# A fused graph and feed-forward kernel: gate matmuls among the last output matmuls, mean transposes and projection moved up

**Trace summary.** How to read it: one execution, slowest core, us unless ns; L and a number is a source line. 1 busy time by engine, 2 the same in 40 slices (tenths; PEclk the granted TensorE clock), 3 DMA queues, 4 the chain that set the end, 5 groups by cost and what they waited for, 6 DMA issues and landing times.

```text
span 2598.1 us, 75112 instructions
## 1 busy us (share of the span) xinstructions
PE 2299.6 (89%) x28615; PEld 1806.1 (70%) x28615; DVE 1828.9 (70%) x4877; ACT 1368.6 (53%) x2931; POOL 1152.8 (44%) x917
## 2 busy tenths in 40 slices
PE   4747787589999999999999999778879999999999
PEld 1534565368888788788788888677756767677776
DVE  8857464468778888688887777688866555655564
ACT  1536676567777777877667776100013333433333
POOL 0746677577777677777666677200000000000000
PEclk6878898799999999999999999899979999999999
DMA  2333333356666566566666666577731111111110
GB/s 68 95 101 111 114 117 120 102 162 191 182 188 181 178 187 183 166 191 195 186 186 198 188 203 182 159 197 196 198 112 37 37 55 37 56 37 50 43 37 33
DMA packets 256190, 341.47 MB, mean 131 GB/s; under 512 B 41292, under 2 KB 228749, under 8 KB 255019
## 3 DMA queue, kind: packets, MB, share of 16 engines
q1 hardware_dynamic: 206372, 225.31, 31.1%
q0 software_dynamic: 49344, 110.52, 12.3%
q10 hardware_dynamic: 117, 0.85, 0.1%
HBM read 197.25 MB, written 179.83 MB: 145 GB/s over the span
## 4 chain that ended last, share of the span: by engine, by line
PE 67%; DVE 11%; DMA 8%; ACT 5%; issue 5%; DVEq 2%; POOL 2%; SPq 0%; POOLq 0%; ACTq 0%
PE bank L635 15%; PE moved L605 10%; PE bank L718 8%; DMA table<-arena 7%; PE moved L731 6%; PE bank L591 5%; PE bank L609 4%; ACT arena L1357 4%; PE bank L726 2%; DVE sums L1029 2%; PE bank L801 2%; DVEq L1022 2%; PE moved L766 2%; PE bank L682 2%; POOL table L1546 2%
## 5 line engine op out<-in xcount | busy, mean ns | idle before, releaser
L1546 POOL DMA_INDIRECT table<-arena x832 | 1077.2, 1295 | 506.6 <-issue 254.5
L1363 ACT ACTIVATE arena<-moved 128x588 bf16<-128x588 f32 x832 | 547.2, 658 | 189.0 <-DMA table<-arena 130.6
L605 PE MATMUL moved<-arena 128*128 128x196 bf16 x4992 | 603.4, 257 | 2.8 <-ACT arena L1363 2.2
L605 PEld LDWEIGHTS moved<-arena 128*128 128x128 f16 x4992 | 459.7, 99 | 98.0 <-issue 11.2
L1357 ACT ACTIVATE arena<-bank 128x512 f32<-128x512 f32 x624 | 373.4, 598 | 284.2 <-PE bank L591 233.5
L1115 DVE TENSOR_TENSOR arena<-arena 128x3072 f16<-128x3072 f16 x208 | 365.2, 1756 | 175.5 <-PE moved L605 174.2
L1029 DVE TENSOR_TENSOR sums<-sums,bank 128x130 f32 x912 | 264.1, 290 | 235.9 <-PE bank L635 103.9
L1556 POOL TENSOR_TENSOR arena<-arena 128x4 f32<-128x4 f32 (+1 forms) x25 | 24.9, 995 | 897.4 <-DVE arena L1274 897.4
L635 PE MATMUL bank<-arena 128*128 128x65 bf16 x8208 | 310.0, 194 | 42.4 <-DVE arena L1015 42.4
L635 PE MATMUL bank<-arena,w_all 128*128 128x65 bf16 x8208 | 309.0, 193 | 26.3 <-DVE w_all L1015 26.3
L635 PEld LDWEIGHTS bank<-arena 128*128 128x128 bf16 x8208 | 287.9, 98 | 50.0 <-DVE arena L1015 49.9
(11 more groups left out here) (230 smaller groups left out, 3107.0 us busy)
## 6 DMA issues: line engine op xcount, KB each, us to landing
arena<-table SPq DMA_DIRECT2D x304, 441.0 KB
arena<-in_attr SPq DMA_DIRECT2D x208, 128.0 KB
table<-arena POOLq DMA_INDIRECT x832
x_ln<-arena SPq DMA_DIRECT2D x98, 128.0 KB
arena<-in_x SPq DMA_DIRECT2D x97, 128.0 KB
arena<-x_ln SPq DMA_DIRECT2D x24, 512.0 KB, 4.9
out_rows<-arena SPq DMA_DIRECT2D x24, 512.0 KB, 3.3
fused_node<-arena SPq DMA_DIRECT2D x98, 32.0 KB
```

The costliest lines, as they stand in the source:

```text
L605: mm = e.matmul(moved8[:, 4 * (n % 2) + h, 0:PW], slot_hot[s % NSLOT][:, t, h * P:(h + 1) * P], upper(s, 0, PW)[:, t, :], start=j == 0, st ...
L1363: e.activation(row_buf[n % NROWS], moved8[:, 4 * (n % 2):4 * (n % 2) + 3, 0:PW], ACT.Copy).then_inc(s_rows, 1)
L1546: e.indirect_dma_start(out=tables[k], out_offset=bass.IndirectOffsetOnAxis(ap=dest[s % 3][:, a:a + 1], axis=0), in_=row_buf[n % NROWS].rea ...
```

**Old kernel.**

| | us |
|---|---|
| median of 3 runs | 2594.23 (2589.82 to 2595.46) |
| profiled execution, its own time | 2599.87 |
| profiled execution, span | 2598.1 |
| TensorE matmuls busy | 2299.6 (89%) |
| VectorE busy | 1828.9 (70%) |
| ScalarE busy | 1368.6 (53%) |

**Reference program.**

```python
# 12500 nodes x 256 features, 212500 edges x 32 attributes, A = 64
x = x + gnn(layernorm(x), edge_index, edge_attr, ...)
x = x + ffn(layernorm(x)[None], ...)[0]

def gnn(x, edge_index, edge_attr, ...):
    node_feat = relu(x @ W_down.T + b_down)
    time_feat = relu(edge_attr @ W_time.T + b_time)
    node_time_feat = segment_sum(time_feat, src) / maximum(counts, 1.0)[:, None]
    fused = relu(concatenate([node_feat, node_time_feat], -1) @ W_fusion.T + b_fusion)
    return x + fused @ W_up.T + b_up

def ffn(x, ...):
    # 4 experts 256 -> 128 -> 64 -> 256, one shared network 256 -> 256 -> 128 -> 256
    all_out, shared = experts_mlp(x, ...), shared_mlp(x, ...)
    gates = softmax(x @ gW + gb)
    topv, topi = top_k(gates, 2)
    return shared + sum(take(all_out, topi) * softmax(topv))
```

**Modification.** In TensorE's program the transposes of the next group's mean go to the head of the iteration, and its projection between the two halves of the shared first layer. They write to the two `BX` banks instead of `BS`, and wait for the evacuation of `BX` (`s_yt`) instead of the gate's (`s_logits`), which the gate matmuls now wait for. The eight gate matmuls no longer stand ahead of the last output matmuls: a loop over the tiles issues one output matmul and then the two gate matmuls of a tile. The wait for the product `e2` (`s_mul`) stands ahead of that loop. VectorE and ScalarE read the new banks, and ScalarE's copy of the transposed mean goes ahead of the first two relus.

```diff
@@ tensor_program
-                if heavy:
-                    layer1(h, "h1_0", lambda a, k: w1[a][:, k, 0:P])
-                    layer1(h, "h1_1", lambda a, k: w1[a][:, k, P:2 * P])
                 if light:
                     e.wait_ge(s_mean, 3 * (g + 1))
                     if g:
-                        e.wait_ge(s_logits, g)
+                        e.wait_ge(s_yt, K * g)
                     for t in range(nt[g]):
-                        mm = e.transpose(bank[BS][0:A, t * P:(t + 1) * P], ntf[:, t, :], ident[:])
+                        mm = e.transpose(bank[BX[0]][0:A, t * P:(t + 1) * P], ntf[:, t, :], ident[:])
                     mm.then_inc(s_ntf_ps, 1)
                 if heavy:
-                    layer1(h, "e1_0", lambda a, k: we1[a][:, 0, k, :])
+                    layer1(h, "h1_0", lambda a, k: w1[a][:, k, 0:P])
                 if light:
                     e.wait_ge(s_ntf_t, g + 1)
-                    e.matmul(bank[BS][0:A, 0:nt[g] * P], wf_time, ntf_t[:, 0:nt[g] * P], start=True, stop=True).then_inc(s_fuse_ps, 1)
+                    e.matmul(bank[BX[1]][0:A, 0:nt[g] * P], wf_time, ntf_t[:, 0:nt[g] * P], start=True, stop=True).then_inc(s_fuse_ps, 1)
+                if heavy:
+                    layer1(h, "h1_1", lambda a, k: w1[a][:, k, P:2 * P])
+                    layer1(h, "e1_0", lambda a, k: we1[a][:, 0, k, :])
...
                 if light:
                     e.wait_ge(s_yt, K * (g + 1))
-                    e.wait_ge(s_pre, g + 1)
-                    for t in range(nt[g]):
+                    if g:
+                        e.wait_ge(s_logits, g)
+                if heavy:
+                    e.wait_ge(s_mul, 2 * h + 2)
+                for t in range(TN):
+                    if heavy and t < nt[h]:
+                        mm = e.matmul(half(BO, t), e2[:, 1, t * P:(t + 1) * P], we3[:, 1, :], start=False, stop=True, skip_group_check=True)
+                        if t == nt[h] - 1:
+                            mm.then_inc(s_out_ps, 1)
+                    if light and t < nt[g]:
                         for k in range(K):
                             mm = e.matmul(bank[BS][:, t * E_:(t + 1) * E_], yt[:, k, t * P:(t + 1) * P], wg[:, k, :], start=k == 0, stop=k == K - 1)
-                    mm.then_inc(s_gate_ps, 1)
-                if heavy:
-                    e.wait_ge(s_mul, 2 * h + 2)
-                    final(h, e2[:, 1, :], we3[:, 1, :], False, True).then_inc(s_out_ps, 1)
+                        if t == nt[g] - 1:
+                            mm.then_inc(s_gate_ps, 1)
@@ vector_program
-                    e.tensor_tensor(pre[:, 0:w], bank[BS][0:A, 0:w], fused_in[g % 2][:, 0:w], ALU.add).then_inc(s_pre, 1)
+                    e.tensor_tensor(pre[:, 0:w], bank[BX[1]][0:A, 0:w], fused_in[g % 2][:, 0:w], ALU.add).then_inc(s_pre, 1)
@@ scalar_program
-                if heavy:
-                    relu(h, "h1_0", h1[:, 0, :], b_1[:, 0:1])
-                    relu(h, "h1_1", h1[:, 1, :], b_1[:, 1:2])
                 if light:
                     w = nt[g] * P
                     e.wait_ge(s_ntf_ps, g + 1)
                     if g:
                         e.wait_ge(s_fuse_ps, g)
-                    e.activation(ntf_t[:, 0:w], bank[BS][0:A, 0:w], ACT.Copy).then_inc(s_ntf_t, 1)
+                    e.activation(ntf_t[:, 0:w], bank[BX[0]][0:A, 0:w], ACT.Copy).then_inc(s_ntf_t, 1)
+                if heavy:
+                    relu(h, "h1_0", h1[:, 0, :], b_1[:, 0:1])
+                    relu(h, "h1_1", h1[:, 1, :], b_1[:, 1:2])
```

**Forecast.** TensorE was taken to bound the 24 node-phase iterations with an old and a new group: 1.35 less 0.08 less some 0.15 us, about 1.1 times 24, adds 27 us. Likeliest 2620 us, range 2603 to 2633.

**After the run.** New time over old: 1.0127, so slower.

| | before | after |
|---|---|---|
| median (us) | 2593.52 (10 runs, 2582.41 to 2598.87) | 2624.47 (9 runs, 2620.79 to 2635.03) |
| ratio, 95% interval | | 1.0127 [1.0109, 1.0145] |
| span of the profiled execution (us) | 2598.1 | 2625.1 |
| TensorE matmuls busy (us) | 2299.6 | 2300.8 |

What follows compares the result with a forecast made beforehand.

Steps and rivals of the forecast that it cites:

- TensorE bounds the node phase, and the last output matmuls need VectorE's second product: 24 two-group node-phase iterations: with the gates no longer covering VectorE's second product, TensorE waits some 1.35 us more.
- Interleaving brings about 0.15 us an iteration: Alternating gate and output matmuls: overlap of weight loads saves some 0.15 us an iteration, 0.45 at most.
- One turn less between ordinary and split-weight matmuls: TensorE's node-phase order: one turn less from ordinary to split-weight matmuls saves about 0.08 us an iteration.
- no wait for the early transposes: Transposes after the interleaved block: their mean is ready at 2209.58, the block ends at about 2210.3, so no wait.
- The rival: product covered and loads hidden: Interleaved block: VectorE's product stays covered, loads are hidden, 0.45 plus 0.08 us times 24, 2582 us; chance of faster 0.05.

**Why the prediction was right.**

It gave 2620 us with a range of 2603 to 2633, and 2624.47 us was measured. The cause that it named is the one that the runs show; its terms were off by 0.04 to 0.15 us an iteration, and one thing that it left out cancelled by luck.

- **TensorE bounds the node phase, and the last output matmuls need VectorE's second product.** So it is: in the kernel before TensorE has no gap there, and after the change it has one of 1.35 us in each of 24 iterations, ended by that product each time. This is the main cause. The wait was always there; 1.8 us of gate matmuls stood in front of it. With the interleave as the only edit the kernel took 2625.9 us with the same wait of 1.35 us; with the gates put back ahead of the wait and the rest of the change kept it took 2596.2 us; with the changed order kept but outputs that read the first product, which was ready, in place of the second (so the result lacks the second pair of experts) it took 2580.5 us.
- **Interleaving brings about 0.15 us an iteration.** This is the term that was mis-sized. It brings nothing that counts: a tile's output and gate matmuls take 0.88 us, four tiles 3.52, and the two blocks took 3.54. Without this credit the sum would have been 1.27 us times 24, or 30.5; the length at full clock rose by 1.31 and the time by 31. The wait was a little short as well. Counted from start to start, as the sum counts it, it is 1.42 us and not 1.35: the first output starts 1.74 us after the spread matmul (2238.03 to 2239.77), where the gates used to start after 0.32. The interleave alone made the iteration 1.43 us longer (25.43 to 26.86), and the part moved up took 0.12 back, which gives the 1.31.
- **One turn less between ordinary and split-weight matmuls, 0.08 us, and no wait for the early transposes.** The transposes and the projection as a whole bring 0.12 us (26.86 us an iteration without them moved, 26.74 with). They meet no wait because the block ends late. Where the block ends earlier they do wait for the mean: 0.43 us with the gates put back ahead of the wait, 0.53 us with the outputs on the product that was ready.
- **The rival: product covered and loads hidden, 2582 us.** Neither half of it holds: the product is not covered, and the interleaved matmuls are no faster than the two blocks. Yet with the wait gone the kernel did take 2580.5 us, by another way that the prediction did not have: the clock.

The prediction left the clock out. For before against after that did no harm, since the profiled runs lose 26.9 and 26.0 us to it in 22 iterations. That was luck and not worked out: the clock fell in 16 iterations before and in 8 after, at about twice the price each, and in two kernels close to the changed one it did not fall at all. Leaving it out also hid what spreading the gates could be worth. The kernel with all gates as one block ahead of the wait and the one with half of them there both take about 26.05 us an iteration at full clock; in the first the clock falls in 15 of 22 iterations, in the second in none, and they took 2596.2 and 2581.5 us. So more than the 31 us hung on the wait: with the wait gone the kernel is 44 us faster, of which (26.74 less 26.05) times 24 is 17 us and 26 us are clock. With half of the gates ahead it is 43 us faster than the change and 10 us faster than the kernel before that ran beside it. What makes the clock stay up there is open.

**What to carry to other kernels.**

Before independent matmuls are moved out from in front of a wait, look for what they cover: the other engine's end against TensorE's start after the move gives the new wait, and here the sum built on it came within 5 us of the measured time. Keep some of them ahead of the wait and spread only the rest: with half of the gates ahead 0.27 us of idle time was left of 1.35. Compare kernels by the length of an iteration at one granted clock, and count separately the iterations in which the clock fell.

**What the runs showed of the hardware.**

The clock fell in a TensorE stream without a gap. In the kernel before it fell about 1 us after the block of gate matmuls (16 records of four columns each), behind which the outputs start at 2180.16. Timeline and clock of TensorE in that stretch:

```profile
2178.36 1.95 PE L801 MATMUL bank<-w_all,arena 128*128 128x4 f32 x16
2180.16 2.58 PE L731 MATMUL moved<-w_all,arena 128*128 128x256 f32 x8
```

```profile
2180.00:2181.00 1.00, 1.00 (x7) 1.00 0.00 0
2181.00:2182.00 1.00, 1.00 (x5) 0.70 0.00 0
2182.00:2183.00 1.00, 1.00 (x4) 0.50 0.09 16
2183.00:2184.00 1.00, 1.00 (x4) 0.50 0.00 0
2184.00:2185.00 1.00, 1.00 (x5) 0.60 0.00 0
2185.00:2186.00 1.00, 1.00 (x6) 1.00 0.00 0
```

The profile counts TensorE as busy all through. The page "TensorE: Matmul & The Clock Gate" of the Trainium skill, section "What's actually happening", says that a gate sets the rate by how busy the array has lately been, with two levels and nothing between. The levels agree (0.50 and 1.00 here, 0.70 and 0.60 where a slice holds both). How busy does not show in the profile's busy share here: it is 1.00 before the fall, during it and after it.

In the iteration of the changed kernel shown above the clock fell after the wait of 1.35 us and the first gate matmuls behind it; over the whole phase it fell less often and for longer. With all or half of the gates spread and the waits at 0.27 to 0.53 us it never fell in 22 iterations, in two kernels. So it fell in two settings: behind sixteen gate records in one block without a gap (16 and 15 of 22 iterations), and behind the wait of 1.35 us with the gates spread (8 and 5 of 22). Which part of either brings it down is not shown; a kernel without gate matmuls, or with other matmuls in their place, was not tried.
